# Routed experts of a two-layer kernel: tokens sorted by expert on the chip, in place of all experts over all tokens

**Profile.** The page is one execution under the profiler, slowest core; times in us unless marked ns, Lnnn a source line. Parts: engine busy times, 40 slices in busy tenths (PEclk is TensorE's granted clock), DMA queues, the critical chain, the costliest instruction groups (busy, mean ns, idle before and its releaser), DMA issues. The chain is left out here.

```text
span 1735.9 us, 26693 instructions
## 1 busy us (share of the span) xinstructions
PE 1594.1 (92%) x8908; PEld 1206.4 (69%) x8908; DVE 1150.3 (66%) x1834; ACT 660.9 (38%) x1194; POOL 822.4 (47%) x650
## 2 busy tenths in 40 slices
PE   4799999999999999999998999999948968898698
PEld 3577788777887778887776888888835634444487
DVE  5798988989888898888963232222268857765132
ACT  4333434343443344443322131131143327766321
POOL 3267666666656667566563241242146123332322
PEclk8899999999999999999999999999969969999899
DMA  3333332332333333233213131221033434442241
GB/s 117 94 110 116 98 107 89 109 115 91 115 91 109 103 119 93 85 109 109 98 37 133 61 118 49 76 96 55 18 138 127 164 99 135 133 146 75 98 139 49
DMA packets 79030, 174.56 MB, mean 101 GB/s; under 512 B 11604, under 2 KB 25620, under 8 KB 78568
## 3 DMA queue, kind: packets, MB, share of 16 engines
q1 hardware_dynamic: 78952, 173.59, 31.4%
HBM read 153.62 MB, written 23.94 MB: 102 GB/s over the span
## 5 line engine op out<-in xcount | busy, mean ns | idle before, releaser
L939 DVE SCALAR_TENSOR_TENSOR ss_cv<-ss_pp,ss_cpar,ss_cv 128x511 f32<-128x511 f32 (+2 forms) x288 | 214.5, 746 | 27.0 <-ACT ss_cv L789 19.5
L959 DVE TENSOR_TENSOR_SCAN ss_Lm<-ss_daz,ss_id 128x1024 f32<-128x1024 f32 x64 | 196.4, 3068 | 0.4
L71 PE MATMUL ss_pp<-xT,wx 128*128 128x512 f32 x384 | 159.2, 415 | 8.6 <-DVE ss_cv L939 4.9
L1990 DVE CUSTOM_DVE_ANT_0 at_junk<-at_p,at_mask 128x128 bf16<-128x128 f32 (+3 forms) x256 | 113.3, 483 | 65.6 <-PE at_p L1771 52.1
L72 PE MATMUL ss_pp<-xT,wx 128*128 128x512 f32 x384 | 151.0, 393 | 0.0
L73 PE MATMUL ss_pp<-xT,wx 128*128 128x512 f32 x384 | 150.5, 392 | 0.0
L1107 POOL TENSOR_TENSOR ss_CD<-ss_din,ss_Cc 128x1024 f32<-128x1024 f32 x48 | 119.9, 2499 | 20.5 <-ACT ss_Cc L809 20.5
L1320 POOL TENSOR_TENSOR mo_sgc<-mo_sgl,mo_comb 128x512 f32<-128x512 f32 x40 | 51.8, 1295 | 153.5 <-ACT mo_sgl L1296 94.8
L1134 POOL TENSOR_TENSOR ss_rstd<-ss_var,ss_half 128x1 f32<-128x1 f32 x64 | 67.3, 1052 | 117.2 <-DVE ss_var L1018 116.6
L1121 POOL TENSOR_TENSOR ss_z<-ss_zf,ss_z 128x512 fp32r<-128x512 f32 x64 | 102.4, 1600 | 28.7 <-ACT ss_z L855 28.6
L1879 ACT ACTIVATE at_PT<-at_p 128x512 f32<-128x512 f32 (+3 forms) x256 | 98.1, 434 | 45.5 <-PE at_p L1790 43.4
(11 more groups left out here) (293 smaller groups left out, 4205.9 us busy)
## 6 DMA issues: line engine op xcount, KB each, us to landing
ss_daz<-daz_dram SPq DMA_DIRECT2D x64, 512.0 KB, 3.9
ss_stage<-w_pieces SPq DMA_DIRECT2D x102, 256.0 KB, 2.7
ss_din<-din_dram SPq DMA_DIRECT2D x48, 512.0 KB, 5.3
mo_comb<-comb_dram SPq DMA_DIRECT2D x20, 512.0 KB, 4.3
mo_gu_in<-w_gu SPq DMA_DIRECT2D x19, 512.0 KB, 5.3
at_QS<-q_stack SPq DMA_DIRECT2D x16, 384.0 KB, 4.9
at_KS<-k_stack SPq DMA_DIRECT2D x16, 384.0 KB, 8.0
mo_dn_in<-w_dn SPq DMA_DIRECT2D x20, 256.0 KB, 4.6
```

Source lines behind the costliest of these rows:

```text
L71: pe.matmul(out, lhs[0], rhs[0], start=start, stop=False)
L939: dve.scalar_tensor_tensor(cv[:, m % 2, i:], pp[:, m % 2, :L - i], cpar[:, m, KC - 1 - i:KC - i], cv[:, m % 2, i:], ALU.mult, ALU.add).the ...
L959: dve.tensor_tensor_scan(Lm[:, j % 2, :], daz[:, j % 2, :], id8[:].rearrange("p h t -> p (h t)"), 0.0, ALU.mult, ALU.add).then_inc(scan, 1)
L1990: dve.tensor_tensor_reduce(junk[:, n % 2, 0:c], p1[:, n % 3, 0:c], mask[:, L - c:L], 1.0, NEG, ALU.add, ALU.max, mx[:, w % 2, i, h:h + 1]) ...
```

**Timings so far.**

| what | value |
|---|---|
| time, median of 3 runs | 1739.62 us (1737.88 to 1741.42) |
| the profiled execution's own time | 1737.97 us |
| its span in the profile | 1735.9 us |
| TensorE matmuls busy | 1594.1 us (92%) |
| VectorE busy | 1150.3 us (66%) |
| ScalarE busy | 660.9 us (38%) |
| GpSimd busy | 822.4 us (47%) |
| mean granted TensorE clock | 0.961 |
| moved by the DMA engines | 174.56 MB, mean 101 GB/s |

**Computes.**

```python
xn = layernorm(x)
s = L0_attn(xn)                       # state-space layer
g = silu(moe(xn)); x = x + s * g
xn = layernorm(x)
x = x + L1_attn(xn) * silu(L1_ffn(xn))

def moe(x2):                          # x2: 1024 x 512
    g_s, u_s = split(x2 @ shared_w_gate_up.T)          # 512 + 512
    shared_out = silu(g_s) * u_s @ shared_w_down.T
    probs = softmax(x2 @ gate_w.T)                     # 16 experts
    topk_vals, topk_idx = top_k(probs, 2)
    topk_vals = topk_vals / sum(topk_vals)
    combine = sum(one_hot(topk_idx, 16) * topk_vals[..., None], axis=1)
    gu = einsum('th,eih->eti', x2, w_gate_up)          # 16 x 1024 x 256
    g, u = split(gu)
    out_e = einsum('eti,ehi->eth', silu(g) * u, w_down)
    return einsum('eth,te->th', out_e, combine) + shared_out
```

**Change tried.** The four shared parts stay as they were, in fp32r over all tokens. The 16 routed experts run only over their own tokens. The first layer norm stores its normalised rows to `xn_dram`, and the routing phase stores the two expert numbers and weights of each token in place of the transposed `comb`. In the expert phase, beside the shared gate and up products, TensorE and VectorE count the tokens of each expert, give each expert whole tiles of 128 places (31 tiles in all, `NT`) and each token two places. Sixteen indirect DMAs of GpSimd scatter the token numbers to their places in DRAM. For each of the 31 tiles, SyncE reads the tile's expert from a register and loads its weights (512 KB and 256 KB, seven buffers), GpSimd gathers 128 rows of `xn_dram` by an indirect DMA (256 KB, three buffers), TensorE turns them by four transposes, and multiplies by gate and up (four matmuls of 256 columns), turns the product of silu(gate) and up, and multiplies by down (one matmul of 512 columns), all in plain fp32. The tile's rows go to `y_dram` (256 KB). Behind the tiles come the down products of the shared parts, and sixteen indirect DMAs gather the two rows of each token, which VectorE weighs and adds.

```diff
-NE, EB, EC = 20, 4, 5
+NR, EB = 16, 4
+NT = 2 * T // P + NR - 1
+NW, NX, NY = 7, 3, 3
...
+            if keep:
+                for i in range(TT):
+                    sp.wait_ge(xn_done[i % 2], i // 2 + 1)
+                    sp.dma_start(xn_dram[i * P:(i + 1) * P, :], xn[:, i, :]).then_inc(xn_kept, 16)
+                sp.wait_ge(xn_kept, 16 * TT)
...
-            dve.tensor_tensor(comb[:], oh[:, 0], oh[:, 1], ALU.add).then_inc(comb_done, 1)
-            for b in range(NB):
-                dve.wait_ge(ct, b + 1)
-                dve.tensor_copy(combT[:, b * L:(b + 1) * L], pc[0:16, b, :]).then_inc(ct_done, 1)
+            link(dve.reciprocal(route[:, :, 2:3], den[:]))
+            dve.tensor_tensor(route[:, :, 3:4], eg[:], route[:, :, 2:3], ALU.mult).then_inc(routed, 1)
...
-def moe_phase(nc, w_gu, w_dn, comb_dram, xT, f_acc):
+def moe_phase(nc, w_gu, w_dn, route_par, xn_dram, slot_dram, y_dram, route_dram, xT, ident, f_acc):
...
+        yg = [sgl[:, 0], sgl[:, 1], af[:, 0], af[:, 1]] + [xg[:, i] for i in range(NX)]
...
+            def routed(t):
+                n = t + EB
+                s = n % NW
+                if n >= NW:
+                    if n - NW < EB:
+                        sp.wait_ge(dnl, n - NW + 1)
+                        sp.wait_ge(gul if n - NW else first_low, n - NW if n - NW else 2)
+                    else:
+                        sp.wait_ge(dt_p, t - NW + 1)
+                e = sp.value_load(owner_u[0:1, t:t + 1], min_val=0, max_val=NR - 1)
+                sp.dma_start(raw_gu[:, s, :], w_gu[bass.ds(e, 1)].rearrange("a p n -> p (a n)")).then_inc(ld_w[s], 16)
+                sp.dma_start(raw_dn[:, s, :], w_dn[bass.ds(e, 1)].rearrange("a p n -> p (a n)")).then_inc(ld_w[s], 16)
+            def keep(t):
+                sp.wait_ge(y_d, t + 1)
+                sp.dma_start(y_dram[t * P:(t + 1) * P, :], yt[:, t % NY, :]).then_inc(y_st[t % NY], 16)
+            for e in range(EB):
+                shared(e)
+            sp.wait_ge(cst, 2)
+            sp.dma_start(slot_dram.rearrange("(s p) o -> s (p o)", p=P), none[:]).then_inc(none_st, 16)
+            sp.wait_ge(owner_done, 1)
+            for t in range(NW - EB):
+                routed(t)
+            sp.wait_ge(sent, 16 * 2 * TT)
+            sp.dma_start(slots[:], slot_dram.rearrange("(s p) o -> s (p o)", p=P)).then_inc(ld_slot, 16)
+            for t in range(NW - EB, NT):
+                routed(t)
+                if t >= NW - 1:
+                    keep(t - NW + 1)
+            for t in range(NT - NW + 1, NT):
+                keep(t)
...
+            def turn(t):
+                pe.wait_ge(got[t % NX], 16 * (t // NX + 1))
+                if t >= 2:
+                    pe.wait_ge(xt_d, t - 1)
+                for k in range(KD):
+                    last = pe.transpose(px[:, t % 2, k * P:(k + 1) * P], xg[:, t % NX, k * P:(k + 1) * P], ident[:])
+                last.then_inc(xt_p, 1)
+            def gate_up(t):
+                n = t + EB
+                pe.wait_ge(ld_w[n % NW], loads(n))
+                pe.wait_ge(xt_d, t + 1)
+                if t >= 2:
+                    pe.wait_ge(act_d, t - 1)
+                for k in range(KD):
+                    last = pe.matmul(pg[:, t % 2, 0:2 * P], xgT[:, t % 2, k * P:(k + 1) * P],
+                                     raw_gu[:, n % NW, k * 2 * P:(k + 1) * 2 * P], start=k == 0, stop=k == KD - 1)
+                last.then_inc(gt_p, 1)
+            def turn_act(t):
+                pe.wait_ge(act_d, t + 1)
+                if t >= 2:
+                    pe.wait_ge(aT_d, t - 1)
+                pe.transpose(pu[:, t % 2, 0:P], act_t[:, t % 2, :], ident[:]).then_inc(at_p, 1)
+            def down(t):
+                pe.wait_ge(aT_d, t + 1)
+                if t >= 2:
+                    pe.wait_ge(y_d, t - 1)
+                pe.matmul(pd[:, t % 2, :], aT[:, t % 2, :], raw_dn[:, (t + EB) % NW, :], start=True, stop=True).then_inc(dt_p, 1)
+            for u, (e, b) in enumerate(units):
+                x = lambda k: both(xT, slice(None), k, slice(b * L, (b + 1) * L))
+                if u == 1:
+                    pe.wait_ge(hot, 4 + TT)
+                    pe.wait_ge(ld_par, 32)
+                    pe.matmul(px[:, 0, 0:(TT + 1) * NR], allone[:], prior[:].rearrange("p i e -> p (i e)"), start=True, stop=False)
+                    pe.matmul(px[:, 0, 0:TT * NR], below, member[:].rearrange("p i e -> p (i e)"), start=False, stop=True).then_inc(ranked, 1)
+                if b == 0 and u:
+                    pe.wait_ge(gul, e)
+                pe.wait_ge(sl_d, max(u - 1, 0))
+                for k in range(KD):
+                    if u == 0 and k % 2 == 0:
+                        pe.wait_ge(first_low, k // 2 + 1)
+                    last = matmul3(pe, pg[:, b, :], both(gu, slice(None), e % 2, k, slice(0, P)), x(k), k == 0, k == KD - 1)
+                last.then_inc(gp, 1)
+                pe.wait_ge(af_d, max(u - 1, 0))
+                for k in range(KD):
+                    last = matmul3(pe, pu[:, b, :], both(gu, slice(None), e % 2, k, slice(P, 2 * P)), x(k), k == 0, k == KD - 1)
+                last.then_inc(up, 1)
+            pe.wait_ge(ld_slot, 16)
+            pe.transpose(px[:, 1, 0:32], slots[:], ident[0:32, 0:32]).then_inc(slot_t, 1)
+            pe.wait_ge(slot_d, 1)
+            pe.wait_ge(sl_d, len(units))
+            pe.wait_ge(af_d, len(units))
+            turn(0)
+            turn(1)
+            gate_up(0)
+            for t in range(NT):
+                if t + 1 < NT:
+                    gate_up(t + 1)
+                turn_act(t)
+                if t + 2 < NT:
+                    turn(t + 2)
+                down(t)
+            pe.wait_ge(dnl, EB)
+            pe.wait_ge(al_d, len(units))
+            pe.wait_ge(y_d, NT)
+            for i in range(TT):
+                pe.wait_ge(f_d, max(i - 1, 0))
+                for e in range(EB):
+                    last = matmul3(pe, pd[:, i % 2, :], both(a, slice(None), e, slice(i * P, (i + 1) * P)),
+                                   both(dn, slice(None), e), e == 0, e == EB - 1)
+                last.then_inc(dp, 1)
...
+            def keep_x(t):
+                act.wait_ge(xt_p, t + 1)
+                if t >= 2:
+                    act.wait_ge(gt_p, t - 1)
+                act.activation(xgT[:, t % 2, :], px[:, t % 2, :], ACT.Copy).then_inc(xt_d, 1)
+            def silu(t):
+                act.wait_ge(gt_p, t + 1)
+                if t >= 2:
+                    act.wait_ge(act_d, t - 1)
+                act.activation(sgt[:, t % 2, :], pg[:, t % 2, 0:P], ACT.Silu).then_inc(st_d, 1)
...
+            low(1)
+            low(2)
+            pool.wait_ge(at_done, 1)
+            pool.wait_ge(none_st, 16)
+            for n, (i, j) in enumerate(pairs):
+                pool.indirect_dma_start(slot_dram, bass.IndirectOffsetOnAxis(ap=at_u[:, j * TT + i:j * TT + i + 1], axis=0),
+                                        tok[:, i:i + 1], None).then_inc(sent, 16)
+                if n == TT - 1:
+                    low(3)
+            pool.wait_ge(slot_d, 1)
+            for t in range(NT):
+                if t >= NX:
+                    pool.wait_ge(xt_p, t - NX + 1)
+                pool.indirect_dma_start(xg[:, t % NX, :], None, xn_dram,
+                                        bass.IndirectOffsetOnAxis(ap=slot_u[:, t:t + 1], axis=0)).then_inc(got[t % NX], 16)
+            for s in range(NY):
+                pool.wait_ge(y_st[s], 16 * len(range(s, NT, NY)))
+            for n, (i, j) in enumerate(pairs):
+                if n >= NG:
+                    pool.wait_ge(f_add, n - NG + 1)
+                pool.indirect_dma_start(yg[n % NG], None, y_dram,
+                                        bass.IndirectOffsetOnAxis(ap=at_u[:, j * TT + i:j * TT + i + 1], axis=0)).then_inc(back[n % NG], 16)
...
+            def counts():
+                dve.wait_ge(ranked, 1)
+                then(dve.tensor_copy(count[:], px[:, 0, TT * NR:(TT + 1) * NR]))
+                then(dve.tensor_scalar(tiles[:], count[:], float(P), 1.0, ALU.is_gt, ALU.add))
+                for c in range(2, TT):
+                    then(dve.scalar_tensor_tensor(tiles[:], count[:], float(c * P), tiles[:], ALU.is_gt, ALU.add))
+                then(dve.tensor_tensor_scan(upto[:], allone[:, 0:NR], tiles[:], 0.0, ALU.mult, ALU.add))
+            def places():
+                then(dve.tensor_tensor(before[:], upto[:], tiles[:], ALU.subtract))
+                then(dve.scalar_tensor_tensor(place[:], before[:].unsqueeze(1).to_broadcast([P, TT, NR]), float(P),
+                                              px[:, 0, 0:TT * NR].rearrange("p (i e) -> p i e", i=TT), ALU.mult, ALU.add))
+                for j in range(2):
+                    then(dve.tensor_tensor(pick[:, j], oh[:, j], place[:], ALU.mult))
+                then(dve.tensor_reduce(at[:], pick[:], AX.X, ALU.add))
```

(203 more changed lines are left out.)

157 lines of the change are left out of this document (53 added, 104 removed).

**Outcome.** The kernel now needs 7.6% less time.

The changed kernel takes 1606.7 us (median of 4 runs, 1605.67 to 1612.24) against 1739.28 us for the kernel before (median of 4): a ratio of 0.9243 with a 95% interval of 0.922 to 0.9267, so 133 us or 7.6% faster. The span of its profile is 1603.5 us, 132.4 us shorter than before.

The account below looks back on a forecast made before the run. The prediction took TensorE to bound the expert phase before, and DMA to bound the tiles after. Start, tiles and tail, 57 + 121 + 32 = 210 us in place of 330, gave 1740 - 120 = 1620 us, range 1580 to 1670.

Parts of the forecast that it names:

- What goes: Expert phase: of TensorE's 329.85 us of fp32r matmuls, 66 us for the shared parts stay and 264 us go.
- What bounds a tile: Routed tiles: DMA, moving 1.31 MB at 360 GB/s in 3.6 us, bounds them, not TensorE's 2.2 us.
- the reading of the timeline before: Plain fp32 price on TensorE: eight matmuls of 128 columns in 1.04 us, so at most 0.13 us per 128 columns.
- The rate of the DMA engines: Routed tiles: 1.31 MB each moves at 360 GB/s, the rate of the fullest stretch before.
- The clock: Routed tiles: TensorE works about 60% of the time, granted clock 0.66; at 1.2 GHz its work nears 4 us.
- The 3.9 us: Routed tiles: the time taken for each tile, so 121 us for 31 tiles.
- An indirect transfer on GpSimd: Scatters and gathers: GpSimd's cost of one lies between 0.5 and 2.7 us, taken as 1.6 us.
- The start of the tiles: Expert phase: places known near 17 us, sixteen scatters end near 43, tiles start near 57 us.
- The tail: Behind the last tile: its store lands and sixteen gathers follow, 32 us, hiding 22 us of shared down products.
- The stages ahead: Before the expert phase: rows stored by the first norm and dropped transposes of the routing phase about cancel.
- the sum of the phase: Expert phase: 57 + 121 + 32 = 210 us in place of 330, so 120 us less.
- The strongest rival: Indirect transfers: each served alone at 5.3 us, expert phase 381 us, whole time 1791 us; slower was given 0.03.

**Why the prediction was right in its sum, and where its steps missed.**

The main cause of the measured 133 us is that each routed expert works on its own tokens alone. Before, 16 experts over 1024 tokens were 1152 fp32r matmuls, 264 us of TensorE, or 2.1 us for each 128 rows of an expert; after, 31 tiles of 128 places cost 3.35 us each, about 104 us. A tile is dearer by six tenths, but there are 31 in place of 128. The difference of 160 us is cut to 129 by the two ends of the phase, where TensorE waits for the list of places and for the rows to come back. That the number of places carries the gain is shown by a run with 16 of the 31 tiles, 50.8 us faster (15 x 3.35 = 50), and that plain fp32 doesn't carry it, by a run of the kernel before with plain fp32 products in its expert phase, which got 81 us longer. The arithmetic of the change costs time; only the sorting gains.

Step by step:

- What goes: 264 us of the 330 us of TensorE. Right. The phase before was 335.7 us with its gaps and its ends, so 5.7 us more were to be had than the sum counted.
- What bounds a tile: wrong. The prediction said that the DMA engines would, at 3.6 us for 1.31 MB, and that TensorE's work was 2.2 us. With the weight loads of 28 tiles left out, the DMA rate fell from 381 to 157 GB/s and the tiles kept their pace; with two of four gate and up matmuls of each tile left out as well, a tile fell from 3.35 to 2.48 us. TensorE binds. With the same two matmuls left out and the loads kept, a tile took 3.2 us, so the DMA engines stand close behind. The step that failed was the reading of the timeline before, "eight matmuls of 128 columns took 1.04 us and two of 512 took 1.02". The eight records are eight transposes, one record each, and say nothing of a matmul's price; the two of 512 are the two records of one matmul. So a plain fp32 matmul of 512 columns costs 0.86 us (414.00 us for 480 of them, in the run with plain fp32 alone) and not 0.51, and one of 256 columns 0.43 and not 0.26.
- The rate of the DMA engines: 360 GB/s over 7 us was the fullest stretch that the prediction took from the kernel before, but not their limit. The tiles ran at up to 403 GB/s, and with TensorE's work cut, a tile's bytes took 3.2 us. The Trainium skill, Perfetto Trace Analysis, section Engine Utilization, gives 358 GB/s as a core's share when both cores of a pair use the memory, and puts what one core can draw when it is alone at about 120% of that. The trace of this program, which runs on one core, agrees: 403 GB/s over 20 us, loads and stores together, is 113% of the share.
- The clock: wrong, as a result of the same misreading. It was to fall toward 0.66, as in a stretch of attention where TensorE was busy 64% of the time, and a tile was set at 3.9 us for it. The granted clock was 0.57 and 0.75 only in the first 20 us, behind TensorE's wait for the first tiles. From 1000 to 1080 TensorE was busy all of the time, and the granted clock was 1.00, the 2.4 GHz level. It stayed there with some idle time too: with two of four gate and up matmuls of each tile left out, TensorE was busy 48.59 of 60 us at a granted clock of 1.00. The 3.9 us don't follow from the prediction's own terms, as 2.2 us at half the clock are 4.4. They came near the measured tile by luck; the misread 2.2 us alone would have given 68 us for 31 tiles. With 3.9 they were set at 121 us, where the trace has 111 from the first turn to the last store.
- An indirect transfer on GpSimd: 1.6 us was the guess; 0.95 us and 0.30 us of issue, 1.26 us together, was measured for most scatters, and 1.43 us on average for the sixteen gathers back. The range given for it held. The Trainium skill, DMA: Bandwidth & Descriptors, section Anatomy of one DMA, puts the fixed cost of a DMA issued by GpSimd at about 2.0 us, most of it the wait for the receipt of the last byte. The fastest scatter landed in 2.1 us, which agrees; the median scatter took 3.2 and the median gather of 256 KB took 6.4 beside the weight loads.
- The start of the tiles: predicted 57 us after the start of the phase, measured 66. The places were known at 22 us and not at 17, and the scatters, though cheaper one by one, took 34 us in place of 26, for two waits of 8.4 and 3.6 us that no row before could show. Each of them ended 0.5 to 0.6 us after the seven scatters ahead of it had all landed. With 2.36 MB of weight loads moved behind the scatters the first wait was 4.9 us shorter and the tiles started at 981.3 in place of 987.0.
- The tail: predicted 32 us, measured 29.
- The stages ahead: said to cancel, they gained 3.5 us. The dropped transposes and their copies were the end of the routing phase's chain, and the rows stored by the first norm land while that phase is still being set up: the next phase starts at 52.7 us in place of 55.9.

So the sum of the phase, 210 us, met 206.6 by luck, by errors that offset each other: 10 us too much on the tiles and 3 on the tail, 9 too little on the start. What was right is that sorting takes away 264 us of TensorE's work and that the tiles cost less than half of it (104 us). The forecast of 1620 us was 13 us high, inside its range, mostly by the 5.7 and 3.5 us that it left out. The strongest rival, that each indirect transfer is served alone at the price of a long load, was not seen: most scatters followed each other at 1.26 us. What came nearest to it was the wait for seven of them to land, twice, 12 us in all.

**What to carry to other kernels.**

Before a cost is taken from merged rows of a trace, match the count of records with the matmuls and transposes of the code: here plain fp32 has two per matmul and one per transpose, and taken for two matmuls the price of one comes out at half. Where two engines both show a share of 1.0, cut the work of each in turn, and of both together; only that tells the one that binds from the one close behind. Sorting tokens by expert pays by the ratio of places to rows (here 3968 to 16384), times the price of a tile's rows in the new arithmetic (here six tenths more), less its ends: 66 us ahead of the first tile's turn and 36 to 37 us behind the last one's, with 31 tiles and with 16.

**What the runs showed of the hardware that was not expected.**

- Over 1040 to 1060 us the DMA engines moved 403 GB/s, loads from and stores to HBM together, and TensorE didn't wait for them.
- One record of a plain fp32 matmul of 512 columns takes 0.43 us at a granted clock of 0.99, so a matmul takes 0.86 us. The Trainium skill, Perfetto Trace Analysis, section Engine Utilization, gives half of TensorE's output rate of 307.2 G elements per second for a form that it calls FP32_LOW_HIGH. As an estimate from that figure, 128 x 512 elements take 0.43 us; the trace agrees for one record, and has two of them in each matmul. No run here shows whether a record of plain fp32 is of that form.
- A transpose of 128 x 128 fp32 is one record, and the next instruction of TensorE follows it at 0.11 us, a quarter of a plain fp32 matmul of 256 columns.
- Seven scatters of 128 numbers went 1.26 to 1.5 us apart, and then the eighth waited for 8.4 us beside 2.36 MB of loads and for 3.6 us without them. In both it started 0.6 us after the seventh had landed (8.8 and 3.9 us from its start), when all seven had. The fifteenth did the same behind the fourteenth. Why at seven was not found, and sixteen gathers in a row had no such wait.
